# A mixture-of-experts decoder layer: experts in pairs, with three accumulating adds for a pair

**Trace summary.** How to read it: one execution, slowest core, us unless ns; L and a number is a source line. 1 busy time by engine, 2 the same in 40 slices (tenths; PEclk the granted TensorE clock), 3 DMA queues, 4 the chain that set the end, 5 groups by cost and what they waited for, 6 DMA issues and landing times.

```text
span 724.4 us, 14696 instructions
## 1 busy us (share of the span) xinstructions
PE 595.9 (82%) x3892; PEld 494.8 (68%) x3892; DVE 390.6 (54%) x1735; ACT 299.1 (41%) x810; POOL 488.8 (67%) x479
## 2 busy tenths in 40 slices
PE   4998879999899999986959990798988788888810
PEld 3877757887688778774826660798878778877810
DVE  3899857888788788864654330143333334333310
ACT  2656555666566566643522220133333333333300
POOL 3666530777777777777777777077777777777770
PEclk9999999999999999998989996799999999999965
DMA  8997203656555433335000110398998899999736
GB/s 253 276 212 142 81 30 109 167 171 177 175 166 166 121 111 96 98 90 178 2 1 16 45 29 0 85 243 237 216 224 211 201 229 216 226 226 210 164 24 117
DMA packets 96759, 103.95 MB, mean 143 GB/s; under 512 B 15397, under 2 KB 83622, under 8 KB 96716
## 3 DMA queue, kind: packets, MB, share of 16 engines
q1 hardware_dynamic: 71356, 88.12, 42.7%
q0 software_dynamic: 25360, 15.36, 14.0%
HBM read 77.94 MB, written 44.90 MB: 170 GB/s over the span
## 4 chain that ended last, share of the span: by engine, by line
POOL 32%; PE 26%; issue 20%; DMA 12%; DVE 6%; ACT 2%; POOLq 0%; DVEq 0%; SPq 0%; ACTq 0%
POOL slots L472 18%; PE ps L606 8%; PE ps L630 8%; POOL out L492 7%; POOL acc L492 6%; DMA out<-yr,tok 5%; DMA acc<-yr,tok 5%; PE ps L624 4%; PE ps L535 1%; DMA bo_all<-bo 1%; PE ps L714 1%; PE ps L699 1%; POOL rs L452 1%; DVE X L930 1%; DVE rsn L904 1%
## 5 line engine op out<-in xcount | busy, mean ns | idle before, releaser
L472 POOL DMA_INDIRECT slots<-rows,idx x256 | 249.3, 974 | 94.8 <-issue 76.5
L492 POOL DMA_INDIRECT out<-yr,tok x64 | 89.4, 1397 | 46.5 <-issue 20.0
L714 PE MATMUL ps<-xeT,EWT 128*128 128x160 f32 x768 | 117.0, 303 | 0.4 <-ACT xeT L869 0.4
L630 PE MATMUL ps<-V,pT 128*128 128x128 f32 (+1 forms) x832 | 100.6, 278 | 10.2 <-ACT pT L825 10.2
L714 PEld LDWEIGHTS ps<-xeT,EWT 128*128 128x128 f32 x768 | 107.8, 192 | 1.1 <-ACT xeT L869 0.6
L606 PE MATMUL ps<-KT,q2T 128*128 128x512 f32 (+1 forms) x256 | 104.7, 532 | 3.9 <-ACT pe L843 3.9
L492 POOL DMA_INDIRECT acc<-yr,tok x64 | 89.3, 1395 | 26.6 <-issue 16.3
L630 PEld LDWEIGHTS ps<-V,pT 128*128 128x128 f32 (+1 forms) x832 | 97.1, 194 | 10.7 <-ACT pT L825 10.7
L731 PE MATMUL ps<-g,EWT 128*128 128x160 f32 x384 | 67.9, 313 | 25.5 <-DVE g L1154 25.5
L1168 DVE COPY tok<-er 80x2 f32<-80x2 f32 x64 | 11.6, 181 | 128.6 <-DMA acc<-yr,tok 66.2
L731 PEld LDWEIGHTS ps<-g,EWT 128*128 128x128 f32 x384 | 53.9, 190 | 31.8 <-DVE g L1154 31.5
(11 more groups left out here) (131 smaller groups left out, 999.9 us busy)
## 6 DMA issues: line engine op xcount, KB each, us to landing
EWT<-ew SPq DMA_DIRECT2D x64, 576.0 KB, 4.3
KT<-ctxT SPq DMA_DIRECT2D x16, 800.5 KB, 4.7
V<-ctxN SPq DMA_DIRECT2D x16, 768.0 KB
slots<-blank SPq DMA_DIRECT2D x2, 3860.0 KB
er<-slots SPq DMA_DIRECT2D x64, 120.6 KB
slots<-rows,idx POOLq DMA_INDIRECT x256
acc<-blank SPq DMA_DIRECT2D x1, 2128.0 KB
out<-pe SPq DMA_DIRECT2D x8, 256.0 KB, 2.2
```

What stands on the lines that cost most here:

```text
L472: pool.indirect_dma_start(slots, bass.IndirectOffsetOnAxis(ap=idx[:, r, k:k + 1], axis=0), rows[:, r, :], None, bounds_check=last_slot, oo ...
L492: pool.indirect_dma_start(acc, bass.IndirectOffsetOnAxis(ap=tok4[:, i, h:h + 1].bitcast(I32), axis=0), yr[:, i, h, :], None, bounds_check= ...
L630: last = mm(ps[:, 6, 0:DIM], pT[0:w, o, n * P:(n + 1) * P], V[0:w, before_batch, n, :], start=(n == 0), stop=(n == KCH - 1))
L714: last = mm(ps[:, bank + p, j * CAP:(j + 1) * CAP], EWT[:, i, f0 + j * P:f0 + (j + 1) * P], xeT[:, p, :], start=True, stop=True)
```

**Timings so far.**

| what | value |
|---|---|
| time, median of 3 runs | 721.9 us (717.27 to 722.22) |
| the profiled execution's own time | 726.33 us |
| its span in the profile | 724.4 us |
| PE (TensorE) busy | 595.9 us, 82% |
| POOL (GpSimd) busy | 488.8 us, 67% |
| DVE (VectorE) busy | 390.6 us, 54% |
| ACT (ScalarE) busy | 299.1 us, 41% |
| the chain that ended last, by engine | POOL 32%, PE 26%, issue 20%, DMA 12% |

**Computes.**

```python
w_topk, idx_topk = jax.lax.top_k(gates, 8)             # gates: 4096 x 64, w_topk then divided by its sum
buf = zeros((64, 160, 128)).at[se, rank].set(x[st], mode='drop')
h = einsum('ech,efh->ecf', buf, expert_w1)             # 64 x 160 x 768
x1, x2 = split(h, 2)
out = einsum('ecf,ehf->ech', x1 * silu(x2), expert_w2) # 64 x 160 x 128
y = where(valid, out[se, rank] * sw, 0)
combined = zeros((T, H)).at[st].add(y)
return x + shared_out + combined
```

**Patch.**

- Two experts form a pair. Of each expert, 128 rows are loaded to a buffer of their own (`erm`), and the 32 last rows of both to one buffer of 64 partitions (`ert`): four row loads for a pair, where there were two.
- The second accumulator now lies in `out` behind the first, from row `SECOND` on, so one add can reach both. The pair's three adds are: 128 rows of the first expert (first accumulator), 32 + 32 rows of both (both accumulators), 128 rows of the second (second accumulator). The first waits for the first main add and the tail add of the pair before; the other two wait for the second main add of the pair before.
- TensorE does three transposes for a pair on the way in and three on the way out, where there were four and four; ScalarE copies the transposed rows once for a pair.
- Weights, rows and results have buffers for 8 experts, and the loop goes by 8 (`TURN`) instead of 4.

```diff
+TAIL = CAP - P          # 32
+PAIR = 2 * CAP
+TURN = 8
+PAIRS = TURN // 2
+SECOND = TOKENS + SPARE
-    acc1 = nc.dram_tensor("acc1", [TOKENS + SPARE, DIM], F32, kind="Internal").ap()
-        EWT = sb("EWT", [P, STEP, EW])
-        er = sb("er", [HALF, STEP, 2, ROW])
+        EWT = sb("EWT", [P, TURN, EW])
+        erm = sb("erm", [P, TURN, ROW])
+        ert = sb("ert", [2 * TAIL, PAIRS, ROW])
...
             def load_rows(e, i):
-                sp.dma_start(er[:, i, :, :], slots[bass.ds(e * CAP, CAP), :].rearrange("(h p) c -> p h c", h=2))\
-                    .then_inc(r_in[i], 16)
+                for h in range(2):
+                    sp.dma_start(erm[:, i + h, :], slots[bass.ds((e + h) * CAP, P), :]).then_inc(r_in[i // 2], 16)
+                    sp.dma_start(ert[h * TAIL:(h + 1) * TAIL, i // 2, :],
+                                 slots[bass.ds((e + h) * CAP + P, TAIL), :]).then_inc(r_in[i // 2], 16)
...
-            def add(e, i, k):
-                if not (isinstance(e, int) and e < 2):
-                    pool.wait_ge(e_add[i % 2], 32 * (2 * k + i // 2))
-                wait_apart(pool, s_blank, e_y, e + 1)
-                for h in range(2):
-                    acc = out if i % 2 == 0 else acc1
-                    pool.indirect_dma_start(
-                        acc, bass.IndirectOffsetOnAxis(ap=tok4[:, i, h:h + 1].bitcast(I32), axis=0),
-                        yr[:, i, h, :], None, bounds_check=last_row, oob_is_err=True,
-                        compute_op=ALU.add).then_inc(e_add[i % 2], 16)
+            def accumulate(values, tokens):
+                return pool.indirect_dma_start(out, bass.IndirectOffsetOnAxis(ap=tokens, axis=0), values, None,
+                                               bounds_check=last_row, oob_is_err=True, compute_op=ALU.add)
+            def add(q, i):
+                if not (isinstance(q, int) and q == 0):
+                    pool.wait_ge(e_addm[0], 16 * q)
+                    pool.wait_ge(e_addt, 16 * q)
+                wait_apart(pool, s_blank, e_y, 2 * q + 1)
+                accumulate(yrm[:, 2 * i, :], tokm[:, 2 * i:2 * i + 1]).then_inc(e_addm[0], 16)
+                if not (isinstance(q, int) and q == 0):
+                    pool.wait_ge(e_addm[1], 16 * q)
+                wait_apart(pool, s_blank, e_y, 2 * q + 2)
+                accumulate(yrt[:, i, :], tokt[:, i:i + 1]).then_inc(e_addt, 16)
+                accumulate(yrm[:, 2 * i + 1, :], tokm[:, 2 * i + 1:2 * i + 2]).then_inc(e_addm[1], 16)
...
+            def rows_in(q, turn, i):                 # TensorE, once for a pair
+                pe.wait_ge(r_in[i], 64 * (turn + 1))
+                if not (isinstance(q, int) and q == 0):
+                    pe.wait_ge(e_xT, q)
+                tr(ps[:, 0, 0:P], erm[:, 2 * i, 0:DIM], ident)
+                tr(ps[:, 0, P:P + 2 * TAIL], ert[:, i, 0:DIM], ident[0:2 * TAIL, 0:2 * TAIL])
+                tr(ps[:, 0, P + 2 * TAIL:PAIR], erm[:, 2 * i + 1, 0:DIM], ident).then_inc(e_xTp, 1)
...
-                    for h in range(2):
-                        last = tr(ps[0:HALF, 6, h * P:(h + 1) * P], yT[:, p, h * HALF:(h + 1) * HALF], ident)
-                    last.then_inc(e_yp, 1)
+                    if p == 0:
+                        tr(ps[:, 6, 0:DIM], yT[:, 1 - a, 0:P], ident).then_inc(e_yp, 1)
+                    else:
+                        tr(ps[:, 7, DIM:2 * DIM], yT[:, 1 - a, P + 2 * TAIL:PAIR], ident)
+                        tr(ps[0:2 * TAIL, 7, 0:DIM], yT[:, 1 - a, P:P + 2 * TAIL], ident).then_inc(e_yp, 1)
...
-                        dve.wait_ge(e_add[p], 32 * (2 * k + i // 2 - 1))    # VectorE, before it writes tok4
+                        for s in (*e_addm, e_addt):                        # VectorE, before it writes tokm, tokt
+                            dve.wait_ge(s, 16 * (k * PAIRS + j - PAIRS + 1))
...
             pool.dma_start(out[0:TOKENS, :].rearrange("(p r) c -> p (r c)", p=P),
-                           acc1[0:TOKENS, :].rearrange("(p r) c -> p (r c)", p=P),
+                           out[SECOND:SECOND + TOKENS, :].rearrange("(p r) c -> p (r c)", p=P),
                            accum_op=ALU.add, max_dma_last_dim=4096).then_inc(f_add, 16)
```

More of the change, by code:

```diff
@@ L41 @@
 SPARE = CAP
-ZROWS = 76
+ZROWS = 64
+TAIL = CAP - P
[3 more added lines that the diff above has]
+SECOND = TOKENS + SPARE
 ROW = DIM + EXPERTS + 1
@@ L213, in decoder_layer @@
         g3 = pTf[:, 0:2 * FCH * BANK].rearrange("p (a j c) -> p a j c", a=2, j=FCH)
-        EWT = sb("EWT", [P, STEP, EW])
-        er = sb("er", [HALF, STEP, 2, ROW])
-        tok4 = sb("tok4", [HALF, STEP, 2])
-        gate4 = sb("gate4", [HALF, STEP, 2])
-        xeT = sb("xeT", [P, 2, CAP])
+        EWT = sb("EWT", [P, TURN, EW])
+        erm = sb("erm", [P, TURN, ROW])
+        ert = sb("ert", [2 * TAIL, PAIRS, ROW])
+        tokm = sb("tokm", [P, TURN], I32)
+        tokt = sb("tokt", [2 * TAIL, PAIRS], I32)
+        second = sb("second", [2 * TAIL, 1], I32)
+        gatem = sb("gatem", [P, TURN])
+        gatet = sb("gatet", [2 * TAIL, PAIRS])
+        xeT = sb("xeT", [P, 2, PAIR])
         sil4 = sb("sil4", [P, 2, FCH * CAP])
         g4 = sb("g4", [P, 2, FCH * CAP])
-        yT = sb("yT", [P, 2, CAP])
-        yr = sb("yr", [HALF, STEP, 2, DIM])
+        yT = sb("yT", [P, 2, PAIR])
+        yrm = sb("yrm", [P, TURN, DIM])
+        yrt = sb("yrt", [2 * TAIL, PAIRS, DIM])
         ps = es.enter_context(nc.psum_tensor("ps", [P, 8, BANK], F32))
@@ L239, in decoder_layer @@
         s_poolc = sem("s_poolc")
+        s_second = sem("s_second")
         a_x = sem("a_x")
@@ L305, in decoder_layer @@
         d_st = [sem("d_st0"), sem("d_st1")]
-        w_in = [sem(f"w_in{i}") for i in range(STEP)]
-        r_in = [sem(f"r_in{i}") for i in range(STEP)]
+        w_in = [sem(f"w_in{i}") for i in range(TURN)]
+        r_in = [sem(f"r_in{i}") for i in range(PAIRS)]
         e_xTp = sem("e_xTp")
@@ L318, in decoder_layer @@
         e_y = sem("e_y")
-        e_add = [sem("e_add0"), sem("e_add1")]
+        e_addm = [sem("e_addm0"), sem("e_addm1")]
+        e_addt = sem("e_addt")
         f_add = sem("f_add")
@@ L365, in _ @@
                              blank[:, h, :].unsqueeze(1).to_broadcast([HALF, EXPERTS, ROW])).then_inc(s_fill, 16)
-            rest = (TOKENS + SPARE) // ZROWS
-            sp.dma_start(acc1.rearrange("(n p) c -> p n c", p=ZROWS),
+            rest = (SPARE + SECOND) // ZROWS
+            sp.dma_start(out[TOKENS:2 * SECOND, :].rearrange("(n p) c -> p n c", p=ZROWS),
                          blank[0:ZROWS, 0, 0:DIM].unsqueeze(1).to_broadcast([ZROWS, rest, DIM])).then_inc(s_fill, 16)
-            sp.dma_start(out[TOKENS:TOKENS + SPARE, :].rearrange("(h p) c -> p h c", h=2), blank[:, :, 0:DIM])\
-                .then_inc(s_fill, 16)
             with sp.Fori(1, BATCHES // 2) as k:
@@ L377, in load_expert @@
                 if after:
-                    sp.wait_ge(e_yTp, e - STEP + 1)
+                    sp.wait_ge(e_yTp, e - TURN + 1)
                 sp.dma_start(EWT[:, i, :], ew[e]).then_inc(w_in[i], 16)
             def load_rows(e, i):
-                sp.dma_start(er[:, i, :, :], slots[bass.ds(e * CAP, CAP), :].rearrange("(h p) c -> p h c", h=2))\
-                    .then_inc(r_in[i], 16)
-            for i in range(STEP):
+                for h in range(2):
+                    sp.dma_start(erm[:, i + h, :], slots[bass.ds((e + h) * CAP, P), :]).then_inc(r_in[i // 2], 16)
+                    sp.dma_start(ert[h * TAIL:(h + 1) * TAIL, i // 2, :],
+                                 slots[bass.ds((e + h) * CAP + P, TAIL), :]).then_inc(r_in[i // 2], 16)
+            for i in range(TURN):
                 load_expert(i, i, False)
@@ L401, in _ @@
                 sp.wait_ge(b_scat[i], 16 * (TOPK * TILES // RING + 1))
-            for i in range(STEP):
+            for i in range(0, TURN, 2):
                 load_rows(i, i)
@@ L405, in _ @@
                 store(chunks - 2 + p, p)
[L406 to L412, removed]
+            with sp.Fori(1, EXPERTS // TURN) as k:
+                for i in range(TURN):
+                    load_expert(k * TURN + i, i, True)
+                    if i % 2 == 0:
+                        sp.wait_ge(e_xTp, k * PAIRS + i // 2 - PAIRS + 1)
+                        sp.wait_ge(e_row, k * PAIRS + i // 2 - PAIRS + 1)
+                        load_rows(k * TURN + i, i)
         @block.gpsimd
         def _(pool):
-            last_slot, last_row = pool.to_reg(SLOTS - 1), pool.to_reg(TOKENS + SPARE - 1)
+            last_slot, last_row = pool.to_reg(SLOTS - 1), pool.to_reg(2 * SECOND - 1)
             pool.memset(ones[:, :], 1.0)
@@ L478, in period @@
                     scatter(t - 4, (r - 4) % RING, range(TOPK))
-            pool.wait_ge(s_fill, 64)
+            pool.wait_ge(s_fill, 48)
             tiles(pool, period)
-            def add(e, i, k):
-                if not (isinstance(e, int) and e < 2):
```

(116 more changed lines are left out.)

**Outcome.** Slower: a run takes 1.9% more time than it did.

| | before | after |
|---|---|---|
| time, median | 722.06 us (717.27 to 724.89, 4 runs) | 735.0 us (734.27 to 736.5, 4 runs) |
| ratio, 95% interval | | 1.0189 [1.0131, 1.0247] |
| span in the profile | 724.4 us | 733.9 us |
| POOL busy | 488.8 us, 67% | 455.9 us, 62% |
| PE busy | 595.9 us, 82% | 597.5 us, 81% |

The adds now cost less, as the page's part 5 says after the change (it answers the earlier trace rows): 99.3 + 45.6 = 144.9 us for 96 adds, where it was 89.4 + 89.3 = 178.7 us for 128. A 128-row add costs 1.55 us and a 64-row add 1.42 us.

What follows compares the result with a forecast made beforehand. DMA and TensorE were to take over from GpSimd, with some landings waited out, at about 6.3 us for a pair: 0.7 us less, times 32 pairs 22 us, giving 699 us, range 683 to 726.

Steps and rivals of the forecast that it cites:

- GpSimd sets the pace before the change: Expert stage: GpSimd's accumulating adds, 1.70 us apart, hold it 6.8 us for a pair, almost never free.
- the add's cost is one of the instruction: GpSimd's adds: cost does not go by rows, since a 128-row scatter at 0.97 us costs less than an 80-row add.
- 5.1 us of issue for a pair: GpSimd after the change: three adds of 1.70 us for a pair, 1.7 us less than four.
- 6.96 us for a pair: GpSimd before the change, steady stretches: pair time counted from 23 adds in 40 us.
- What takes over is TensorE and DMA: Expert stage after the change: these two bound it, with some landings waited out, about 6.3 us for a pair.
- The loop through the tail add: Both accumulators tied together: tail add's landing 3.8 us, then next main add 1.70 us, makes 5.5 us.
- The forecast's rival, 738 us: Expert stage: add cost and landing grow with rows, 7.5 us for a pair; slower by over 1% had 0.15.
- the final addition of the accumulators stays: Kernel end: the last add of the two accumulators stays, as do the scatters ahead of the stage.
- Faster at 0.72: Whole kernel: chance of 0.72 given to the change making it faster by over 1%.
- the 7.4 us for a pair that a late landing brings: Loop through the tail add: 7.4 us instead of 5.5 us when the landing takes 5.7 us.

**Why the prediction was wrong.**

The main cause: the tail add makes every pair wait for a landing. The pair's tail add may only start when the second main add of the pair before has landed. That took 5.2 us from its issue, and with 0.8 to 1.0 us of waking up and 1.7 us for the tail add, one second main add started 7.7 to 7.9 us after the other, where a pair took 7.3 us before the change. The 33.8 us of issue that the change saves (178.7 us of adds became 144.9) thus turned into waits. With the tail adds sent to a tensor of their own and waiting only for each other, the kernel took 704.3 us instead of 735.0; with the same three adds, the tail add put last, it took 779.0.

This accounts for the saving that did not come. Of the 9.5 us that the profile after the change is longer than the one before, 4.2 lie between the first and the last add; another 4.45 are a longer closing drain of GpSimd, whose cause stays open (below).

Point by point:

- **GpSimd sets the pace before the change, and the add's cost is one of the instruction.** Right. An add of 32, 64, 80 and 128 rows cost 1.33, 1.42, 1.40 and 1.55 us. The forecast had 5.1 us of issue for a pair where 5.4 were measured. Its 6.96 us for a pair before the change, counted from 23 adds in one stretch of 40 us, was low: the starts of the adds give 7.3.
- **What takes over is TensorE and DMA, at 6.3 us for a pair.** Right as a floor only: with the tails apart a pair took 6.3 us and TensorE was busy 76.9 of 80 us. In the changed kernel nearly every pair took 7.1 us or more while weights were loaded.
- **The loop through the tail add: its landing of 3.8 us in the common case, then the next main add of 1.70 us, 5.5 us in all.** This is the step that failed. That a loop of landings now bounds the pair was seen; the loop and its sizes were wrong. The sum took the tail add's landing for the one that counts, where the second main add's does, which is issued after it. It took a landing of the kernel before, 3.8 us, where the changed kernel shows 5.2, and filed 5.7 us as an exception. And it left out the 0.8 to 1.0 us between a landing and the start of the add that waited for it. The tail add's own loop would have let a pair through in an estimated 6.1 us (3.3 of landing, 1.0 of waking up, 1.85 for the first main add). The second main add's, 5.2 + 0.8 + 1.7, gives the 7.7 us that were measured, 0.4 us over the pair before.
- **The forecast's rival, 738 us.** It named the loop that did decide, the tail add and then the landing of the main add behind it, at 7.5 us for a pair. Its reason did not hold: it had 128 rows cost 2.2 us and land after 6.1 because they are more rows, and they cost 1.55 and landed 0.3 us later than 64 where no weights were loaded. That 738 us is close to the 735.0 measured is in part luck: 4.45 us of the outcome are the drain, which the rival did not have.
- **Why 3.8 us was enough before.** From the start of an accumulator's last add to its next one lay that add itself and two adds to the other accumulator, 3 x 1.70 = 5.1 us. So a landing of 3.8 us left GpSimd waiting for almost nothing: in the 80 us in the middle of the stage its waits beyond the 0.30 us before every add came to 5.1 us, and after the change to 23.5. In the timeline of the kernel before, the add to `acc` of 595.75 landed after 3.80 us, and the next one to `acc` came 5.46 us after it:

```profile
595.75 1.40 POOL L492 DMA_INDIRECT acc<-yr,tok  x1 [0.30 <-issue]
597.81 1.39 POOL L492 DMA_INDIRECT out<-yr,tok  x1 [0.66 <-issue]
599.51 1.40 POOL L492 DMA_INDIRECT out<-yr,tok  x1 [0.30 <-issue]
601.21 1.40 POOL L492 DMA_INDIRECT acc<-yr,tok  x1 [0.30 <-DVE yr L1161]
```

- **Why the landing grew.** The weights are part of it: without their loads in the stage the same adds landed in 3.3 us and the kernel took 689.4. The likely reason that it is 5.2 and not 3.8 is order in time. VectorE waits for a main add to land before it copies new tokens, and SyncE waits for that copy before it loads rows, then weights, so the loads keep step with the adds. In the middle of the stage the second main add started 0.6 to 0.8 us ahead of a weight load, mostly with another one 2.2 us behind that, and landed after 4.5 to 5.7 us; the tail add started some 2.5 us ahead of the load and landed after 3.0 to 3.5. With four adds for a pair and the same buffers and loads, the 128-row adds whose landing the trace gives started 2.3 to 3.0 us ahead of a load and landed after 3.5 to 4.3 us, while a 32-row add 0.5 us ahead of one took 5.28. So neither the rows nor the larger buffers make the 5.2 us. That the load right behind the add is what delays it is read from these times and was not tried by itself.
- **The rest of the change is not free.** The change seen in parts, by the time from first to last add: the new layout with four adds for a pair took 243.4 us instead of the 232.0 before; three adds with the tails apart took 202.6; the coupling brought that back to 236.3. So merging the tail adds still gained 7 us over the same layout with four adds, and 34 us of what it could have gained went to the coupling. The forecast put the layout's own cost at nothing. Where its 11.4 us lie beyond the 0.15 us of issue for a pair was not tried.
- **The end.** The forecast said that the final addition of the accumulators stays. The DMA did (13.5 us to landing against 13.2), but GpSimd's closing drain behind it took 6.16 us instead of 1.71. That is 4.45 of the 9.5 us between the two profiles. The drain was 1.87 us when each pair had four adds in the same layout, and 6.16 us in all seven kernels with three. Moving the code by 32 or 96 instructions and adding 16 small DMAs left it there, so neither code loading nor the number of packets explains it; its cause stays open.
- **Faster at 0.72.** Too sure: the forecast had named the 7.4 us for a pair that a late landing brings, and its range, up to 726 us, left no room for it.

**What to carry to other kernels.**

When two chains of dependent DMAs alternate on one engine, each hides the other's landing; an instruction that belongs to both chains saves its own issue and uncovers a landing. Before merging such instructions, write down for each one the work that lies between its issue and the first wait for it, and hold against it the landing under the traffic of that stage plus the waking up, 0.8 to 1.0 us here. Take every loop of waits through the merged instruction, not only the one through its own landing. Count a stage's saving only down to the longest such loop, not to the engine's busy time.

**What the runs showed of the hardware.**

- An accumulating indirect DMA cost GpSimd 1.33 us for 32 rows and 1.55 us for 128, while a 128-row scatter without accumulation cost 0.97 us.
- With the DMA engines half idle (0.48), a 64-row add landed 3.0 us after its issue and a 128-row add 3.3 us; the Trainium skill, "DMA: Bandwidth & Descriptors", section "Anatomy of one DMA — SWDGE (gpsimd) path", puts most of a small DMA's time into a fixed part for setup and completion, and the 0.3 us for twice the rows agrees. Beside the weight loads the 128-row add took 5.2 us when it started 0.6 to 0.8 us ahead of a load, and 3.9 us when it started 2.3 to 3.0 us ahead.
- From the landing of an add to the start of the add that waited for it 0.8 to 1.0 us passed on GpSimd, where two adds back to back were 0.30 us apart.
- GpSimd's closing drain is part of the measured time. It took 1.71 and 1.87 us in the two kernels with four adds for a pair and 6.16 us in the seven with three.
